# A graph layer's neighbour sum: high and low halves on one scale in the same PSUM columns, degree from a 257th column, mean in one step

**Trace summary.** One profiled execution on the slowest core, in us unless ns is written; L12 is line 12 of the kernel. 1 busy time (PEld: TensorE's weight loads), 2 busy tenths in 40 slices (PEclk: granted clock), 3 DMA queues, 4 the chain that ended last, 5 costly groups with the idle time before them and its releaser, 6 DMA issues.

```text
span 593.9 us, 13385 instructions
## 1 busy us (share of the span) xinstructions
PE 535.5 (90%) x4332; PEld 424.0 (71%) x4332; DVE 457.9 (77%) x1207; ACT 214.6 (36%) x630; POOL 210.6 (35%) x286
## 2 busy tenths in 40 slices
PE   1799995379999999999999999999999977799995
PEld 0466764257788777787777877778887765688884
DVE  4686575978799999899998999989989987365302
ACT  0457764223344333443323433234332321321230
POOL 1887883921232222322323223232232213401502
PEclk9999998579999999999999999999999999799999
DMA  8732244002311101111010110101101001400300
GB/s 252 237 97 73 78 135 127 23 29 76 104 45 55 54 29 44 36 53 53 26 47 32 53 53 26 53 27 53 53 26 42 28 26 34 124 0 19 98 8 35
DMA packets 29561, 36.58 MB, mean 62 GB/s; under 512 B 3480, under 2 KB 24805, under 8 KB 29402
## 3 DMA queue, kind: packets, MB, share of 16 engines
q1 hardware_dynamic: 26298, 29.90, 15.4%
q0 software_dynamic: 2128, 5.22, 2.9%
q10 hardware_dynamic: 1104, 1.06, 0.6%
HBM read 21.83 MB, written 14.32 MB: 61 GB/s over the span
## 4 chain that ended last, share of the span: by engine, by line
issue 41%; PE 19%; DVE 17%; POOL 15%; ACT 4%; DMA 3%; POOLq 1%; DVEq 1%; SPq 0%; ACTq 0%
PE bank L1441 6%; PE bank L1452 5%; DVE oh L863 4%; POOL rs L539 3%; POOL xb L541 3%; POOL x1b L562 2%; POOL gxb L548 2%; POOL rs L558 2%; DVE hid L789 2%; PE bank L1406 2%; DMA xn<-in_x 2%; POOL e L448 1%; POOL rs L545 1%; DVE xb L952 1%; ACT oh L607 1%
## 5 line engine op out<-in xcount | busy, mean ns | idle before, releaser
L863 DVE TENSOR_TENSOR oh<-iota_n,blk 128x1024 f16<-128x1024 f16 x320 | 177.6, 611 | 2.3 <-ACT blk L634 1.3
L1406 PE MATMUL bank<-xn,adj 128*128 128x512 f16 x400 | 90.8, 382 | 0.0
L644 ACT ACTIVATE adj<-bank 128x320 f16<-128x320 f32 x160 | 62.2, 443 | 75.0 <-PE bank L1282 74.9
L1317 PE MATMUL bank<-x1t,w 128*128 128x128 f32 x640 | 77.0, 278 | 0.6 <-ACT x1t L658 0.5
L1327 PE MATMUL bank<-w,hid 128*128 128x256 f32 x320 | 77.1, 384 | 0.0
L1282 PE MATMUL bank<-oh 128*128 128x80 f16 x1280 | 62.3, 206 | 14.0 <-DVE oh L863 13.7
L1317 PEld LDWEIGHTS bank<-x1t,w 128*128 128x128 f32 x640 | 73.0, 192 | 2.0 <-ACT x1t L658 0.7
L1282 PEld LDWEIGHTS bank<-oh 128*128 128x128 f16 x1280 | 57.2, 102 | 22.8 <-DVE oh L863 10.7
L1406 PEld LDWEIGHTS bank<-xn,adj 128*128 128x128 f16 x400 | 39.4, 99 | 45.9 <-issue 1.3
L1327 PEld LDWEIGHTS bank<-w,hid 128*128 128x128 f32 x320 | 57.8, 190 | 6.2
L539 POOL TENSOR_TENSOR rs<-ves,minus_half 128x1 f32<-128x1 f32 x20 | 17.9, 895 | 115.5 <-DVE ves L894 115.5
(11 more groups left out here) (200 smaller groups left out, 910.9 us busy)
## 6 DMA issues: line engine op xcount, KB each, us to landing
xq_d<-hid SPq DMA_DIRECT2D x40, 128.0 KB, 1.7
io<-xq_d SPq DMA_DIRECT2D x40, 128.0 KB, 2.2
xb_d<-xb SPq DMA_DIRECT2D x20, 256.0 KB, 2.1
io<-in_x SPq DMA_DIRECT2D x19, 128.0 KB, 2.1
out<-xb SPq DMA_DIRECT2D x19, 128.0 KB, 1.9
w<-in_w SPq DMA_DIRECT2D x2, 1024.0 KB, 5.5
f<-in_f SPq DMA_DIRECT2D x2, 1024.0 KB, 7.3
xn<-in_x SPq DMA_DIRECT2D x3, 640.0 KB, 11.8
```

The source lines that it names most:

```text
L644: A.activation(adj[:, a.par, :, w * WPU * W:(w + 1) * WPU * W], pW[w % 2][:, 0:WPU * KEYS].rearrange("p (d c) -> p c d", c=NT), ACT.Copy). ...
L863: i = V.tensor_tensor(oh[:, w % OH, :, :].rearrange("p e (m r) -> p e m r", r=DUP), iota_n[:, 0:n].rearrange("p (m r) -> p m r", r=DUP).un ...
L1317: i = T.matmul(pH[m // 4][:, (m % 4) * P:(m % 4 + 1) * P], w_sb[:, k, m * P:(m + 1) * P], xt[:, k, :], start=(k == 0), stop=(k == DK - 1))
L1406: i = T.matmul(pG[:, :], adj[:, a.par, c, :], xn16[:, c, :], start=(c == 0), stop=(c == NT - 1))
```

**Starting point.**

| | before |
|---|---|
| median of three runs | 594.92 us |
| profiled execution, its own time | 595.68 us |
| its span in the profile | 593.9 us |
| TensorE matmul busy | 535.5 us (90%) |
| VectorE busy | 457.9 us (77%) |
| ScalarE busy | 214.6 us (36%) |
| GpSimd busy | 210.6 us (35%) |
| mean granted TensorE clock | 0.966 |

**Task.**

```python
xn = _layernorm(x, axis=-1)
messages = xn[src]
sums = segment_sum(messages, dst, num_segments=2500)
counts = segment_sum(ones_like(dst), dst, num_segments=2500)
aggr = sums / maximum(counts, 1.0)[:, None]
x = x + (aggr @ W_l.T + xn @ W_r.T + b_r) + mix(xn)   # mix: 8-head linear attention, Wo, layernorm, 256-1024-256 ReLU, layernorm
x = x + ffn(_layernorm(x, axis=-1))   # router weight per token, 1,249 tokens chosen by top-k, 256-1024-256 GELU on those, scaled, added in place
```

**Patch.** With x a normalised token, the high half is `fp16(2048*x)` and the low half `2048*x` less that, in fp16. Both are on one scale and are summed in the same 256 columns of PSUM. `xn16` gets a 257th column of 2048, from which the degree comes (times 2048), and the matmuls of one column go. ScalarE makes the first half and VectorE the second, both within `qkv`; GpSimd's loop goes. The mean is made by VectorE in one operation, straight into `at_in`. The state of the attention is reported ready (`num`) after its own matmuls and no longer after the degree's. In the branch that is taken only if the edges can't be laid out in blocks, the sums are scaled after their loop; that branch does not run on these inputs.

In the code, columns 0 to 255 of `xn16` hold the remainder and columns 256 to 511 the rounded value, next to the column of 2048.

```diff
@@ -143,7 +143,7 @@
         xn = xn_m[:, :].rearrange("p (c f) -> p c f", c=NT)
-        xn16 = sb("xn16", [P, NT, 2 * D], f16)
+        xn16 = sb("xn16", [P, NT, 2 * D + 2], f16)
         acc_m = sb("acc", [P, NT * D])
...
@@ -164,7 +164,6 @@
-        scale_lo = sb("scale_lo", [P, 1])
...
@@ -227,11 +225,10 @@
-        deg = sb("deg", [P, 3])
+        deg = sb("deg", [P, 2])
...
-        agg1 = sb("agg1", [P, D])
...
@@ -309,8 +306,8 @@
-            f_in scop rows2_in xnb x1b atm
-            sx ssrc sdst sg soh smm sc sacc""".split()
+            f_in scop rows2_in xnb x1b
+            sdeg sx ssrc sdst sg soh smm sc sacc""".split()
...
@@ -379,7 +376,7 @@
-                sp.dma_start(xg_d.rearrange("(c p) f -> p c f", p=P), xn16[:, :, :]).then_inc(s["sx"], 16)
+                sp.dma_start(xg_d.rearrange("(c p) f -> p c f", p=P), xn16[:, :, 0:2 * D]).then_inc(s["sx"], 16)
...
@@ -450,7 +447,7 @@
-            link(G.memset(scale_lo[:, :], LO))
+            link(G.memset(xn16[:, :, 2 * D:2 * D + 2], LO))
...
@@ -496,17 +493,6 @@
 
-            with pool.Fori(0, NT) as t:
-                c16 = Chain(pool, s["x16c"], 2, t)
-                wait_apart(pool, s["xn_ready"], t + 1, (s["var"], 1))
-                xt = xn[:, bass.ds(t, 1), :].rearrange("p a f -> p (a f)")
-                hi = xn16[:, bass.ds(t, 1), 0:D].rearrange("p a f -> p (a f)")
-                lo = xn16[:, bass.ds(t, 1), D:2 * D].rearrange("p a f -> p (a f)")
-                c16(G.tensor_copy(hi, xt), met=(s["var"], 1))
-                c16(G.tensor_tensor(lo32[:, :], xt, hi, ALU.subtract), met=(s["var"], 1))
-                G.tensor_tensor(lo, lo32[:, :], scale_lo[:, :].broadcast_to([P, D]), ALU.mult).then_inc(s["x16"], 1)
-
-
             pool.wait_ge(s["flag"], 1)
...
@@ -599,6 +585,9 @@
                     A.activation(xt_s[:, t.par, :], pT[t.par][:, 0:D], ACT.Copy).then_inc(s["xTc"], 1)
+                    A.activation(xn16[:, bass.ds(t.i, 1), D:2 * D].rearrange("p a f -> p (a f)"),
+                                 xn[:, bass.ds(t.i, 1), :].rearrange("p a f -> p (a f)"), ACT.Copy,
+                                 scale=LO).then_inc(s["x16c"], 1)
                 t = st.back(2)
...
@@ -640,7 +629,7 @@
                 if w == 0:
-                    wait(act, s["num"], a.back(2).done())
+                    wait(act, s["agg"], a.back(2).done())
                 A.activation(adj[:, a.par, :, w * WPU * W:(w + 1) * WPU * W],
...
@@ -665,11 +654,6 @@
                     i.then_inc(s["rel"], 1)
-                if t1.real():
-
-                    act.wait_ge(s["aggr"], t1.done())
-                    A.activation(at_in[:, 0:2, :].rearrange("p k f -> p (k f)"), agg1[:, :], ACT.Copy,
-                                 scale=deg[:, 2:3]).then_inc(s["atm"], 1)
                 if t2.real():
...
@@ -795,6 +779,11 @@
                     V.tensor_tensor(kb[:, :], pKV[t.par][:, 0:D], row["bk"], ALU.add).then_inc(s["kc"], 1)
+                    dve.wait_ge(s["x16c"], t.done())
+                    V.scalar_tensor_tensor(out=xn16[:, bass.ds(t.i, 1), 0:D].rearrange("p a f -> p (a f)"),
+                                           in0=xn[:, bass.ds(t.i, 1), :].rearrange("p a f -> p (a f)"), scalar=LO,
+                                           in1=xn16[:, bass.ds(t.i, 1), D:2 * D].rearrange("p a f -> p (a f)"),
+                                           op0=ALU.mult, op1=ALU.subtract).then_inc(s["x16"], 1)
                 if st.j is None and st.n in between:
...
@@ -844,12 +833,19 @@
                         dve.wait_ge(s["sc"], n + 1)
-                        V.scalar_tensor_tensor(out=ab, in0=pG[:, D:2 * D], scalar=1 / LO, in1=ab, op0=ALU.mult,
-                                               op1=ALU.add).then_inc(s["sc"], 1)
+                        V.tensor_tensor(ab, pG[:, D:2 * D], ab, ALU.add).then_inc(s["sc"], 1)
                         V.tensor_tensor(db, pN[:, 0:1], db, ALU.add).then_inc(s["sc"], 1)
...
                     V.tensor_copy(dcol[:, :], didx[:, :]).then_inc(s["sacc"], 1)
+                V.tensor_scalar(dacc[:, :], dacc[:, :], 1.0, LO, ALU.max, ALU.mult).then_inc(s["sdeg"], 1)
+                dve.wait_ge(s["sdeg"], 1)
+                V.reciprocal(dacc[:, :], dacc[:, :]).then_inc(s["sdeg"], 1)
+                dve.wait_ge(s["sdeg"], 2)
+                for b in range(NT):
+                    i = V.tensor_scalar(acc[:, b, :], acc[:, b, :], dacc[:, b:b + 1], None, ALU.mult)
+                i.then_inc(s["sdeg"], 1)
+                dve.wait_ge(s["sdeg"], 3)
 
...
@@ -868,24 +864,21 @@
                 lk = Chain(dve, s["atc"], 4, t.i)
-                wait(dve, s["atm"], t.back(1).done())
                 dve.wait_ge(s["num"], t.done())
                 state = pN[:, 0:DK * CW].rearrange("p (k c) -> p k c", k=DK)
-                V.tensor_tensor(deg[:, 0:1], pN[:, DK * CW:DK * CW + 1], dacc[:, bass.ds(t.i, 1)], ALU.add)
                 lk(V.tensor_scalar(den[:, 0, :].rearrange("p (k h) -> p k h", k=DK), state[:, :, P:CW], 1e-6, None,
                                    ALU.add))
-                V.tensor_scalar(deg[:, 1:2], deg[:, 0:1], 1.0, None, ALU.max)
                 lk(V.reciprocal(den[:, 1, :], den[:, 0, :]))
-                lk(V.reciprocal(deg[:, 2:3], deg[:, 1:2]))
                 wait(dve, s["T1"], t.back(1).done())
...
                 dve.wait_ge(s["agg"], t.done())
-                lk(V.tensor_tensor(agg1[:, :], pG[:, 0:D], acc[:, bass.ds(t.i, 1), :].rearrange("p a f -> p (a f)"),
-                                   ALU.add))
-                V.scalar_tensor_tensor(out=agg1[:, :], in0=pG[:, D:2 * D], scalar=1 / LO, in1=agg1[:, :],
+                lk(V.tensor_scalar(deg[:, 0:1], pG[:, D:D + 1], LO, None, ALU.max))
+                lk(V.reciprocal(deg[:, 1:2], deg[:, 0:1]))
+                V.scalar_tensor_tensor(out=at_in[:, 0:2, :].rearrange("p k f -> p (k f)"), in0=pG[:, 0:D],
+                                       scalar=deg[:, 1:2], in1=acc[:, bass.ds(t.i, 1), :].rearrange("p a f -> p (a f)"),
                                        op0=ALU.mult, op1=ALU.add).then_inc(s["aggr"], 1)
...
@@ -1031,7 +1024,7 @@
                 if lot == 0:
-                    dve.wait_ge(s["num"], NT)
+                    dve.wait_ge(s["agg"], NT)
                 else:
...
@@ -1354,7 +1347,7 @@
                     pe.wait_ge(s["att"], t1.done())
-                    pe.wait_ge(s["atm"], t1.done())
+                    pe.wait_ge(s["aggr"], t1.done())
                     wait(pe, s["T2c"], t1.back(1).done())
...
@@ -1392,8 +1385,9 @@
                     for k in range(DK):
-                        T.matmul(pN[:, k * CW:(k + 1) * CW], qs[:, a.par, k * P:(k + 1) * P], kvm[:, k, :],
-                                 start=True, stop=True)
+                        i = T.matmul(pN[:, k * CW:(k + 1) * CW], qs[:, a.par, k * P:(k + 1) * P], kvm[:, k, :],
+                                     start=True, stop=True)
+                    i.then_inc(s["num"], 1)
                 if t2.real():
...
@@ -1403,16 +1397,14 @@
                     for c in range(NT):
-                        i = T.matmul(pG[:, :], adj[:, a.par, c, :], xn16[:, c, :], start=(c == 0), stop=(c == NT - 1))
+                        T.matmul(pG[:, 0:D + 1], adj[:, a.par, c, :], xn16[:, c, D:2 * D + 1], start=(c == 0),
+                                 stop=False)
+                        i = T.matmul(pG[:, 0:D], adj[:, a.par, c, :], xn16[:, c, 0:D], start=False, stop=(c == NT - 1))
                         if step == NT - 1 and c == NT // 2 - 1:
...
                         count_over(0, 1)
-                    for c in range(NT):
-                        i = T.matmul(pN[:, DK * CW:DK * CW + 1], adj[:, a.par, c, :], one16[:, :], start=(c == 0),
-                                     stop=(c == NT - 1))
-                    i.then_inc(s["num"], 1)
             steps(pe, NT + 2, mix)
...
```

More of the change, by code:

```diff
@@ L206, in gps_layer @@
         hid_m = sb("hid", [P, 2 * H])
-        lo32, at = over(hid_m, 0, [P, D])
-        xt_s, at = over(hid_m, at, [P, 2, D])
+        xt_s, at = over(hid_m, 0, [P, 2, D])
         win0, _ = over(hid_m, at, [EP, NW], f16)
```

**Estimate beforehand.** The prediction took TensorE to bound the tile loop; 0.6 to 0.7 us saved a tile, 12 to 14 us over 20 tiles, and zero from the first stage gave 594.9 - 13.5, about 581.5 us, range 576 to 590.

**Outcome.** Run time went down by 1.6%.

The kernel after takes 584.65 us (median of 4 runs, 583.48 to 585.12) beside 594.58 us before (four runs, 593.76 to 595.58); the ratio is 0.984 with a 95% interval of 0.982 to 0.986. It is faster by 9.9 us, where 13.4 us had been forecast (594.9 to 581.5). The profiled spans are 593.9 and 583.3 us.

A forecast was written before the change was run, and what follows sets the result against it.

The forecast's parts named there:

- TensorE bounds the loop, so what it saves comes off the end: Tile loop: TensorE, busy 319.77 of 320 us, sets the pace at about 18.75 us a tile; its saving shortens the kernel.
- VectorE stays at 91 to 92% and does not take over: Tile loop: VectorE loses a 0.41 us add and one small operation, staying at 91 to 92% of a shorter tile.
- The saving of TensorE, 0.6 to 0.7 us a tile: Neighbour sum and degree in the loop: 5.16 us a tile becomes 4.44 to 4.56 us, saving 12 to 14 us over 20 tiles.
- The fear of an unhidden second weight load in each pair of matmuls, 617 us: Neighbour sum: 98 ns exposed on each of 400 pairs costs 39 us against 17 us saved; slower had chance 0.06.
- The first stage: zero, as TensorE is full there and one more operation fits on each of the others: First stage: GpSimd's split goes, ScalarE and VectorE each fit one more operation of about 0.4 us; counted as zero.

**Why the prediction was right in direction and range, and where a step failed.**

The main cause of the measured outcome: from the fourth tile on VectorE's list of operations, about 18.4 us a tile before the change and 18.26 us after it, sets the pace of the loop. After the change it does so alone; before, TensorE was the later one in some tiles, which made 18.47 us of the 18.4 us. So the 0.5 to 0.7 us of TensorE's time that the change takes from a tile shortens a tile by 0.21 us. By the profiled executions, which are 10.6 us apart, the 19 steps of the loop gave 4.5 us, the stretch ahead of it 7 us, and the stretch behind it took 0.8 us back. With 19 of 20 degree matmuls taken out of the kernel before, and nothing else changed, the time was 591.37 us, 3.6 us less than before and 1.6 us of that in the 19 steps, where a loop bound by TensorE would give 9 us (0.69 - 0.22 = 0.47 us in each). With one operation of VectorE taken out of the kernel after, and TensorE's work unchanged, the time was 576.83 us, 7.8 us less than after, 5.0 us of that in the loop.

- **"TensorE bounds the loop, so what it saves comes off the end": this step failed.** It rested on a busy share of 319.77 us in 320. In that view records overlap: the 512-column matmuls of the neighbour sum are 379 ns long by the lines, but follow each other every 216 ns, so a wait of one or two tenths of a microsecond disappears under the record before it. The steps between tiles show the limit. Where VectorE has slack, in tiles 1 and 2, a step takes 18.27 us before and 17.79 us after, and from tile 4 on 18.47 and 18.26 us (the forecast had put it at 18.75 us). Part of that difference is TensorE's own, as those first tiles are written out and the later ones rolled: with VectorE relieved the rolled step after the change was 17.95 us, so VectorE's share of the 18.26 us is 0.31 us. The Trainium skill (Perfetto Trace Analysis, Identifying the Most-Contended Engine) warns that the busy share of matmuls is a bad measure for TensorE and points to MFU (its share of the peak rate) and to the share of weight loads. By the latter TensorE stood at 258.68 of 320 us, 81%, and VectorE at 91%, and VectorE was the engine to look at, as the runs showed. The 81% makes TensorE look further from the limit than it was before the change: 18.27 us of a step of 18.47 us.
- **"VectorE stays at 91 to 92% and does not take over": failed with it.** 91% was already full. Its list has gaps between dependent operations and waits which TensorE's speed does not remove, such as 0.5 us a tile for GpSimd's power in the first normalisation (7.9 us in 16 waits between 170 and 470 us). VectorE's operations for heads and mean took 311.66 - 309.79 = 1.87 us before and 302.52 - 300.86 = 1.66 us after: 0.21 us. The step fell by the same 0.21 us (18.47 to 18.26), but that is in part chance: 0.08 us, which VectorE had waited for TensorE before, went too, and a longer wait for GpSimd at the router's normalisation (1.52 instead of 1.39 us in every second tile) took 0.07 us back. The forecast had 0.41 us and one small operation, from the lengths of the records; but independent operations overlap there (0.06 us from one small start to the next), and the new chain through maximum, reciprocal and scaling is serial.
- **The saving of TensorE, 0.6 to 0.7 us a tile, was a little too large.** The forty shorter matmuls took 4.49 us, within the 4.44 to 4.56 us forecast. The degree was read from one tile, 0.84 us, and only six of the 20 tiles are of that kind; the others show 0.69 to 0.70 us. So the saving is 0.52 us in most tiles and 0.57 us in the mean, 11 us over 20 tiles instead of 12 to 14. In those six tiles a gap of a quarter of a microsecond behind the degree went as well.
- **The fear of an unhidden second weight load in each pair of matmuls, 617 us, was unfounded.** Pairs of matmuls with 257 and 256 columns started every 0.22 us, with a load of 98 ns each.
- **"The first stage: zero, as TensorE is full there and one more operation fits on each of the others" failed, in our favour.** It gave 3.45 us. VectorE's operation that writes q took 699 ns in the mean beside GpSimd's split and 444 ns without it, and ScalarE waited for it 20.9 us in 16 waits before and 7.3 us in 4 after. From tile to tile the gain is small, 3.35 us before and 3.28 us after in the middle of the stage; 2.4 us of it lie in the last four steps. With the split put back as dead work, whose results nothing reads, the kernel took 587.61 us, 3.0 us more. That shows GpSimd's work as the cause; the way through the operation for q is read from the durations. The Trainium skill (GPSIMD Engine Reference, 1. Specifications) says that GpSimd's SBUF interfaces are shared with VectorE and that VectorE operations with two inputs in SBUF contend with it; the trace agrees, with 0.83 to 0.90 us for that operation next to GpSimd and 0.42 us alone.
- **The first tile of the second stage was not in the sum, and gave 3.5 us.** There TensorE really waits for the mean. Before, VectorE began the heads only behind the degree, at 127.97 us, and TensorE's transposes started 3.5 us after the end of the sum (127.08 to 130.60); after, the heads are done before the sum ends, and it is 1.30 us. Behind the wait before, TensorE's granted clock was down, to a mean of 0.72 from 130 to 136 us; after, it is 1.00 from 126 us on. With 19 of the 20 degree matmuls taken out of the kernel before, the stretch from the first one-hot to the first copy of `x1t` was 0.8 us shorter. With the mean put back in two steps in the kernel after, the transposes started 1.87 instead of 1.30 us after the sum. So some 2 us are left for the earlier report of the heads and for the clock; that is read from the traces, and no run changes them alone.

The time fell into the range by luck: two gains ahead of the loop that the forecast did not have, 7 us together, made up for most of the 9 us that the loop did not give.

**What to carry to other kernels.**

Don't take TensorE's busy share as proof that it bounds a loop: compare its time from block start to block start with the step of the loop, and find a tile in which the other engines have less to do. Take one in the same rolled code, if there is one: here the tiles written out were 0.16 us faster than the rolled ones with VectorE relieved (17.79 and 17.95 us). In a loop in which two engines are within two or three per cent of each other, relief of one is worth the distance to the other and no more (here 0.08 us a tile for 0.47 us of TensorE's work); the price of an operation on a full in-order engine is the time to the start of the next one, not the length of its record. An engine far from the limit (GpSimd here) can still slow the one that matters, so moving its work away can pay although TensorE is never seen to wait for it.

**What the runs showed that was not expected.**

- The mean in one VectorE operation with three inputs is no gain: with a two-input add on VectorE and the scaling on ScalarE the kernel took 580.26 us, 4.4 us less than the change as made, 2.3 us of it in the 19 loop steps. About 0.06 us a tile is the shorter operation and 0.07 us a shorter wait for GpSimd.
- Behind the loop the same code took 97.4 to 100.9 us in kernels that differ only in what comes ahead of it. The largest part is TensorE's clock at the start of the second network: 24 weight-load records took 7.88 us at a granted clock of 0.53 in one kernel and 5.07 us at 1.00 in another. So 2.8 us of a difference between two kernels can come from there alone. Whether the kernel or the single execution decides it is open.
- Twenty matmuls of one column, each with a load of 128 columns, went every 35 ns (0.69 us), while 80-column ones with the same load went every 46 ns (0.74 us for sixteen).
